# Flamingo block on one core: the last stage's operands transposed by DMA, SBUF to SBUF, instead of by TensorE

**Profiler page.** One profiled execution on the slowest core, in us unless ns is written; L12 is line 12 of the kernel. 1 busy time (PEld: TensorE's weight loads), 2 busy tenths in 40 slices (PEclk: granted clock), 3 DMA queues, 4 the chain that ended last, 5 costly groups with the idle time before them and its releaser, 6 DMA issues. The chain is left out here.

```text
span 2350.6 us, 35529 instructions
## 1 busy us (share of the span) xinstructions
PE 2099.9 (89%) x12062; PEld 1197.9 (51%) x12163; DVE 1558.6 (66%) x2651; ACT 642.5 (27%) x1263; POOL 659.7 (28%) x523
## 2 busy tenths in 40 slices
PE   6862898999699975899999999699999999999998
PEld 1221545555477753566666666344444444444443
DVE  8957666763378863555555563487777777787775
ACT  1112122212266651444344444111111111111110
POOL 4544444242022222443333332011111111111110
PEclk9985899999899996999999999799999999999999
DMA  8746233121377753343333332000000000000000
GB/s 276 239 142 221 89 113 126 45 84 47 128 251 252 254 182 86 108 132 105 114 106 109 107 113 67 30 14 27 27 27 13 27 27 27 18 22 27 27 22 9
DMA packets 134028, 225.51 MB, mean 96 GB/s; under 512 B 20486, under 2 KB 45062, under 8 KB 133968
## 3 DMA queue, kind: packets, MB, share of 16 engines
q1 hardware_dynamic: 111280, 179.54, 23.8%
q10 hardware_dynamic: 12544, 23.66, 3.2%
q0 software_dynamic: 10144, 21.53, 3.0%
HBM read 166.68 MB, written 62.70 MB: 98 GB/s over the span
## 5 line engine op out<-in xcount | busy, mean ns | idle before, releaser
L2079 PE MATMUL bank<-upT,xqT 128*128 128x512 bf16 x1152 | 272.9, 379 | 2.5
L2079 PE MATMUL bank<-gateT,xqT 128*128 128x512 bf16 x1173 | 272.2, 381 | 3.3 <-DVE xqT L2012 1.9
L2102 PE MATMUL bank<-downT,mhT 128*128 128x512 bf16 x1200 | 270.1, 382 | 3.3 <-issue 1.8
L1960 POOL TENSOR_TENSOR hq<-hr,hscale 128x1024 f32<-128x1024 f32 x50 | 95.6, 1912 | 562.8 <-DVE hr L2055 562.8
L1983 ACT ACTIVATE mact<-bank 128x512 f32<-128x512 f32 x100 | 59.8, 598 | 585.7 <-PE bank L2079 585.7
L2102 PEld LDWEIGHTS bank<-downT,mhT 128*128 128x128 bf16 x1200 | 118.0, 98 | 147.2 <-issue 5.8
L2079 PEld LDWEIGHTS bank<-upT,xqT 128*128 128x128 bf16 x1200 | 117.5, 98 | 142.0 <-issue 0.7
L2079 PEld LDWEIGHTS bank<-gateT,xqT 128*128 128x128 bf16 x1200 | 117.8, 98 | 128.7 <-issue 2.8
L1762 PE MATMUL bank<-xgT,wT 128*128 128x400 bf16 x768 | 134.2, 337 | 1.3 <-DVE xgT L1656 1.3
L2040 DVE TENSOR_TENSOR hraw<-mact,bank 128x512 f32<-128x512 f32 x100 | 68.3, 683 | 99.6 <-ACT mact L1983 99.6
L1330 PE MATMUL bank<-xsT,gu 128*128 128x256 bf16 (+1 forms) x1152 | 130.5, 275 | 0.9 <-DVE xsT L1254 0.8
(11 more groups left out here) (263 smaller groups left out, 3839.4 us busy)
## 6 DMA issues: line engine op xcount, KB each, us to landing
crow<-in_ctx SPq DMA_DIRECT2D x32, 512.0 KB, 5.6
arow<-in_ctx ACTq DMA_DIRECT2D x32, 512.0 KB, 3.8
gu_raw<-in_L_ffn_w_gate SPq DMA_DIRECT2D x16, 704.0 KB
gu_raw<-in_L_ffn_w_up SPq DMA_DIRECT2D x16, 704.0 KB
slots_d<-zeros SPq DMA_DIRECT2D x4, 2048.0 KB, 13.7
xs<-slots_d SPq DMA_DIRECT2D x16, 512.0 KB
down_raw<-in_L_ffn_w_down SPq DMA_DIRECT2D x16, 512.0 KB
eout_d<-eo SPq DMA_DIRECT2D x32, 256.0 KB, 2.1
```

What stands on the lines that cost most here:

```text
L1960: pool.tensor_tensor(blocks(hq[:, :]), blocks(hr[:, :]), wide(hscale[:, :], MXB), ALU.mult).then_inc(hdq_done, 1)
L2079: ins = pe.matmul(bank[2 * u + v][:, :], xqT[k][:, a, c, :], w[:, h, c, i0:i0 + D], start=n == 0, stop=n == 11)
L2102: ins = pe.matmul(bank[6][:, :].rearrange("p (r q) -> p r q", r=4), hT[:, a, c, :], downT[:, h, 2 * j + c // 4:16:4, c % 4, :], start=n == ...
```

**Old kernel.**

| | us |
|---|---|
| median of 3 runs (lowest to highest) | 2350.99 (2350.71 to 2351.56) |
| span of the profiled execution | 2350.6 |
| PE, DVE, ACT, POOL busy | 2099.9, 1558.6, 642.5, 659.7 |
| silu, L1983, mean of one | 0.598 |
| product with silu, L2040, mean of one | 0.683 |
| residual add, L2029, mean of one | 1.128 |
| first matmul of consecutive groups: down, rows' transposes, gate | 1913.43, 1918.62, 1919.05 |
| first matmul of consecutive groups: gate, up, hidden transposes, gate | 1919.05, 1921.64, 1924.23, 1925.11 |
| in 1530 to 2330 us (800 us): PE, DVE, ACT, POOL busy | 794.4, 606.7, 118.0, 133.2 |
| in 1530 to 2330 us: granted TensorE clock, DMA share | 1.00, 0.07 |
| normalizing of consecutive tiles begins (L1997) | 1901.16, 1934.43 |

**Reference program.**

```python
def _mx_dequant(t):                      # blocks of 32 along the last dim
    scales = jnp.maximum(max_abs / 448.0, 1e-30)
    q = (blocks / scales[..., None]).astype(jnp.float8_e4m3fn).astype(jnp.float32)
    return (q * scales[..., None]).reshape(rows, feat)
def _mx_linear(x2d, w):
    return _mx_dequant(x2d) @ _mx_dequant(w).T
def _L1_ffn_ref(x, gate_w, up_w, down_w):
    gate = _mx_linear(x2d, gate_w)
    up = _mx_linear(x2d, up_w)
    h = jax.nn.silu(gate) * up
    return _mx_linear(h, down_w)
...
x = x + jnp.tanh(g_ffn[1]) * _L1_ffn_ref(_layernorm(x, axis=-1), ...)
```

**Modification.** Rows and hidden values stay in token layout until they are bf16: ScalarE writes the HI part and GpSimd the LO part into `xb` and `hb`, SBUF to SBUF, and `dma_start_transpose` on SyncE's queue moves them into `xqT` and `hT`. A tile has five such transfers of 128 x 1,024 bf16 (256 KB): one for the rows, four for the hidden halves. TensorE's transposes and the evictions after them are gone. `hq`, `hb` and `hT` have two buffers, and the down product uses banks 6 and 7 in turn. The order on each engine is new; the residual add comes one tile later than before, and ScalarE's HI copy of the second hidden half stands ahead of the next tile's silus.

```diff
         xin = [sb(f"mxin{k}", [P, D]) for k in range(2)]
         xres = [sb(f"mxres{k}", [P, D]) for k in range(2)]
         xn, xr, xm, xq = (sb(n, [P, D]) for n in ("mxn", "mxr", "mxm", "mxq"))
+        xb = [sb(f"mxb{k}", [P, 2, D], BF16) for k in range(2)]
         xqT = [sb(f"xqT{k}", [P, 2, DC, P], BF16) for k in range(2)]
         xamax, xscale, xinv = (sb(n, [P, D // MXB]) for n in ("xamax", "xscale", "xinv"))
         stats, mv, rstd, power = sb("mstats", [P, 6]), sb("mmv", [P, 2]), sb("mrstd", [P, 1]), sb("mpower", [P, 1])
         act_g = [sb(f"mact{k}", [P, D]) for k in range(2)]
-        hraw, hr, hm, hq = (sb(n, [P, HF]) for n in ("hraw", "hr", "hm", "hq"))
+        hraw, hr, hm = (sb(n, [P, HF]) for n in ("hraw", "hr", "hm"))
+        hq = [sb(f"hq{k}", [P, HF]) for k in range(2)]
+        hb = [sb(f"hb{k}", [P, 2, HF], BF16) for k in range(2)]
         hamax, hscale, hinv = (sb(n, [P, HF // MXB]) for n in ("hamax", "hscale", "hinv"))
-        hT = sb("mhT", [P, 2, 8, P], BF16)
-        xin_in, xres_in, out_sent = ([sem(f"{n}{k}") for k in range(2)] for n in (
-            "mxin_in", "mxres_in", "out_sent"))
+        hT = [sb(f"mhT{k}", [P, 2, 8, P], BF16) for k in range(2)]
+        xin_in, xres_in, out_sent, xT_in, hT_in = ([sem(f"{n}{k}") for k in range(2)] for n in (
+            "mxin_in", "mxres_in", "out_sent", "xT_in", "hT_in"))
         dve_c, pool_c, power_set = sem("dve_c6"), sem("pool_c6"), sem("power_set")
         stat_done, rstd_done, xn_done = sem("mstat"), sem("mrstd_done"), sem("mxn_done")
-        xround_done, xdq_done, x_ps, xq_hi, xq_lo = (sem(n) for n in (
-            "xround_done", "xdq_done", "mx_ps", "xq_hi", "xq_lo"))
+        xround_done, xdq_done, xq_hi, xq_lo = (sem(n) for n in ("xround_done", "xdq_done", "xq_hi", "xq_lo"))
         gu_ps, silu_done, h_done = sem("mgu_ps"), sem("msilu"), sem("mh_done")
-        hround_done, hdq_done, hT_ps, hT_hi, hT_lo = (sem(n) for n in (
-            "hround_done", "hdq_done", "mhT_ps", "mhT_hi", "mhT_lo"))
...
+        def dma_count(t, k, each=16):
+            return t * (each // 2) + (each if k == 0 else each // 2)
 
...
+                def turn_rows(t, k):
+                    sp.wait_ge(xq_hi, t + 1)
+                    sp.wait_ge(xq_lo, t + 1)
+                    apart(sp)
+                    if later(t, 2):
+                        sp.wait_ge(gu_ps, 4 * t - 4)
+                        apart(sp)
+                    sp.dma_start_transpose(xqT[k][:, :, :, :].rearrange("p h c s -> p (h c) s"),
+                                           xb[k][:, :, :].rearrange("p h d -> p (h d)")).then_inc(xT_in[k], 16)
+
+                def turn_hidden(t, j):
+                    q = 2 * t + j
+                    sp.wait_ge(hq_hi, q + 1)
+                    apart(sp)
+                    if later(t, 1):
+                        sp.wait_ge(down_ps, q - 1)
+                        apart(sp)
+                    sp.dma_start_transpose(hT[j][:, HI, :, :], hb[j][:, HI, :]).then_inc(hT_in[j], 16)
+                    sp.wait_ge(hq_lo, q + 1)
+                    apart(sp)
+                    sp.dma_start_transpose(hT[j][:, LO, :, :], hb[j][:, LO, :]).then_inc(hT_in[j], 16)
...
+                def part(t, k):
+                    if later(t, 2):
+                        send(t - 2, k)
+                    if later(t, 1):
+                        turn_hidden(t - 1, 1)
+                    if not last_of(t, NT):
+                        turn_rows(t + 1, 1 - k)
+                    if not isinstance(t, int) or t < NT - 3:
+                        sp.wait_ge(xn_done, t + 2)
+                        apart(sp)
+                        load(xin, t + 3, 1 - k, xin_in)
+                    turn_hidden(t, 0)
                 repeat(sp, Steps(sp, None), NT, part, unroll=2, tail=3)
+                send(NT - 2, NT % 2)
+                turn_hidden(NT - 1, 1)
...
+                def rows_lo(t, k):
+                    pool.wait_ge(xq_hi, t + 1)
+                    pool.tensor_tensor(xb[k][:, LO, :], xq[:, :], xb[k][:, HI, :], ALU.subtract).then_inc(xq_lo, 1)
+
+                def hidden(t, j):
+                    q = 2 * t + j
+                    pool.wait_ge(hround_done, q + 1)
+                    pool.tensor_tensor(blocks(hq[j][:, :]), blocks(hr[:, :]), wide(hscale[:, :], MXB),
+                                       ALU.mult).then_inc(hdq_done, 1)
+                    pool.wait_ge(hq_hi, q + 1)
+                    pool.tensor_tensor(hb[j][:, LO, :], hq[j][:, :], hb[j][:, HI, :],
+                                       ALU.subtract).then_inc(hq_lo, 1)
                 rows(0)
-
-                def part(t, _):
...
+                def part(t, k):
+                    if later(t, 1):
+                        hidden(t - 1, 1)
                     if not last_of(t, NT):
                         rows(t + 1)
-                    for j in range(2):
-                        q = 2 * t + j
-                        pool.wait_ge(hround_done, q + 1)
-                        if later(t, 1) or j:
-                            pool.wait_ge(hT_ps, 2 * q)
-                        pool.tensor_tensor(blocks(hq[:, :]), blocks(hr[:, :]), wide(hscale[:, :], MXB),
-                                           ALU.mult).then_inc(hdq_done, 1)
-                repeat(pool, st, NT, part, tail=1)
...
                 def rows_hi(t, k):
-                    act.wait_ge(x_ps, t + 1)
-                    act.activation(xqT[k][:, HI, :, :].rearrange("p c s -> p (c s)"), bank[7][:, :],
-                                   ACT.Copy).then_inc(xq_hi, 1)
-
-                def hidden_hi(q):
-                    for v in range(2):
-                        act.wait_ge(hT_ps, 2 * q + v + 1)
-                        act.activation(hT[:, HI, 4 * v:4 * v + 4, :].rearrange("p c s -> p (c s)"),
-                                       bank[4 + v][:, :], ACT.Copy).then_inc(hT_hi, 1)
+                    act.wait_ge(xdq_done, t + 1)
+                    if later(t, 2):
+                        act.wait_ge(xT_in[k], dma_count(t - 2, k))
+                    act.activation(xb[k][:, HI, :], xq[:, :], ACT.Copy).then_inc(xq_hi, 1)
+
+                def hidden_hi(t, j):
+                    act.wait_ge(hdq_done, 2 * t + j + 1)
+                    if later(t, 1):
+                        act.wait_ge(hT_in[j], 32 * t)
+                    act.activation(hb[j][:, HI, :], hq[j][:, :], ACT.Copy).then_inc(hq_hi, 1)
+
+                def silu(t, j, v):
+                    act.wait_ge(gu_ps, 4 * t + 2 * j + v + 1)
+                    act.activation(act_g[v][:, :], bank[v][:, :], ACT.Silu).then_inc(silu_done, 1)
                 rows_hi(0, 0)
 
                 def part(t, k):
-                    for j in range(2):
-                        q = 2 * t + j
-                        for v in range(2):
-                            act.wait_ge(gu_ps, 2 * q + v + 1)
-                            act.activation(act_g[v][:, :], bank[v][:, :], ACT.Silu).then_inc(silu_done, 1)
-                            if v == 0 and j == 1 and not last_of(t, NT):
-                                rows_hi(t + 1, 1 - k)
-                        if later(t, 1) or j:
-                            hidden_hi(q - 1)
+                    if later(t, 1):
+                        hidden_hi(t - 1, 1)
+                    silu(t, 0, 0)
+                    silu(t, 0, 1)
+                    if not last_of(t, NT):
+                        rows_hi(t + 1, 1 - k)
+                    silu(t, 1, 0)
+                    hidden_hi(t, 0)
+                    silu(t, 1, 1)
                 repeat(act, Steps(act, None), NT, part, unroll=2, tail=1)
-                hidden_hi(2 * NT - 1)
+                hidden_hi(NT - 1, 1)
 
...
+                def gated(t, j, v):
+                    dve.wait_ge(silu_done, 4 * t + 2 * j + v + 1)
+                    dve.tensor_tensor(hraw[:, v * D:(v + 1) * D], act_g[v][:, :], bank[2 + v][:, :],
+                                      ALU.mult).then_inc(h_done, 1)
+
+                def quantized(t, j):
+                    q = 2 * t + j
+                    if later(t, 1) or j:
+                        dve.wait_ge(hdq_done, q)
+                    dve.wait_ge(h_done, 2 * q + 2)
+                    mx_scales(dve, st, hraw[:, :], hamax[:, :], hscale[:, :], hinv[:, :])
+                    mx_round(dve, st, hraw[:, :], hinv[:, :], hr[:, :], hm[:, :])
+                    dve.tensor_tensor(hr[:, :], hr[:, :], hm[:, :], ALU.subtract).then_inc(hround_done, 1)
 
...
                 def add(t, k):
-                    dve.wait_ge(y_ps, t + 1)
+                    dve.wait_ge(down_ps, 2 * t + 2)
                     dve.wait_ge(xres_in[k], dma_count(t, k))
 
                     row = xres[k][:, :].rearrange("p (q r) -> p r q", r=4)
-                    dve.scalar_tensor_tensor(out=row, in0=bank[6][:, :].rearrange("p (r q) -> p r q", r=4),
```

(144 more changed lines are left out.)

**After the run.** The kernel now needs 1.5% less time.

The changed kernel takes 2316.88 us, median of 4 runs (2310.16 to 2318.79), against 2351.27 us before, measured beside it. The ratio is 0.9848, 95% interval 0.9836 to 0.9860: about 34 us less. The profiled execution has a span of 2315.6 us, against 2350.6.

What follows compares the result with a forecast made beforehand. With transposes gone, a loop through VectorE (32.0 us a tile) was to bound the last stage, above TensorE's 31.1. Saving 31 us over 24 tiles, less 6 to 8 at the ends, nets about 24: 2327 us, range 2306 to 2350.

Steps and rivals of the forecast that it cites:

- TensorE's need without transposes: Last stage: with transposes gone, TensorE alone needs six groups of 24 matmuls at 5.18 us, 31.1 us a tile.
- The new loop: Last stage: waits through VectorE, GpSimd and ScalarE close a loop of 32.0 us a tile, nearly as long as before.
- the link: Twice a tile, GpSimd's scaling, ScalarE's copy and the silu take 3.8 us, with VectorE having almost nothing to do.
- the stretch from the normalizing to the next product: The loop's rows part on VectorE, before its next product, counted at 7.22 us a tile.
- The saving over 24 tiles: Last stage: a tile goes from 33.3 to about 32.0 us, saving 31 us over 24 tiles.
- The two ends: First rows and last hidden half pass ScalarE, GpSimd and a DMA before TensorE starts, costing 6 to 8 us.
- The transposing DMAs: Five 256 KB transfers a tile, landing in about 3 us, may take 6.4 us each before they bind.
- The feared 8 us a transfer: Strongest opposing case: 8 us per queued transposing DMA, 40 us a tile, kernel near 2520 us; slower overall had chance 0.18.
- The slack of the hidden halves: Transposed hidden halves have 10 us or more to spare before their product needs them.
- The clock: Last stage: TensorE's granted clock should stay high despite about a microsecond of idle time.

**Why the prediction was right, and where a step was off.**

**The main cause.** The kernel became 34 us faster (2351.27 to 2316.88) because TensorE set the pace of the last stage, and 2.2 us a tile of transposes left it. With 20 idle transposes a tile put back on TensorE, and all the rest of the change kept, the kernel took 2349.28 us, 0.9991 of the time before, and a tile 33.26 us as before. Of the 2.2 us only about 1.5 came out, since a new loop of waits through VectorE, GpSimd and ScalarE, 31.8 us a tile, took over as the limit.

**TensorE's need without transposes, put at 31.1 us a tile: right.** When the new loop was shortened by two edits (ScalarE's last silu ahead of its copy, and GpSimd's LO subtraction cut to 32 columns), TensorE became the whole chain and a tile took 31.13 us.

**The new loop, put at 32.0 us a tile: right to 0.2 us, as errors in its parts partly cancel.** The loop through VectorE, GpSimd's scaling, ScalarE's copy and the silu takes 31.79 us. That it is the limit, and TensorE no longer, is shown by leaving out a third of the down product: TensorE was then idle for 29.7 us in ten tiles and a tile still took 31.86 us. The parts: the link in which VectorE waits for GpSimd's scaling, the copy and the silu was put at 3.8 us, twice a tile, and measured 3.60 and 3.67 us; the stretch from the normalizing to the next product was put at 7.22 us and measured 6.83 (1924.02 to 1930.85), as VectorE waited 1.07 us for GpSimd's root instead of 1.46. Missed was that one product of VectorE (the scaling by the inverse, 1,024 columns) takes 1.69 instead of 1.22 us when GpSimd's subtraction for the rows overlaps its start.

**The saving over 24 tiles, put at 31 us: right.** Measured between the first gate matmuls of tiles 0 and 24: 32.3 us.

**The two ends, put at 6 to 8 us against the change: wrong in the net.** The step was that the first rows and the last hidden half now pass ScalarE, GpSimd and a DMA before TensorE can start. These handovers cost 5.1 us, a little less than said: from the first normalizing to the first gate matmul 13.25 us (1487.72 to 1500.97) instead of 11.10 (1488.44 to 1499.54), and from the end of VectorE's last quantizing to the last down product 8.45 us (2294.69 to 2303.14) instead of 5.51 (2332.64 to 2338.15). What the step left out is that the new order also moves work away from the end. One down product, 5.2 us, now stands behind the last gate and up products, where it runs while VectorE quantizes the last half; two groups of four transposes, 0.9 us, left that stretch; and VectorE no longer evicts before the last quantizing, 1.0 us. The last tile up to its last silu took 26.10 us, not 32.15. So the ends gave 2.7 us (1.4 - 6.0 + 1.9) instead of costing 7: 9.7 us, nearly all of the difference between the 2327 us of the forecast and the 2316.88 measured. (In the 1.4 lie 0.7 us that the stage began earlier.) This account is read from the starts in the two traces; no run changes the place of that down product alone.

**The transposing DMAs: right in the landing, too high in the slack.** Their landing was assumed to be about 3 us and was 3.1; with nine transfers a tile instead of five the kernel took 2317.33 us, against 2316.88. The feared 8 us a transfer did not come. The slack of the hidden halves was put at 10 us or more. The LO part of one is issued at 1912.74 and its down product starts at 1920.53, 7.8 us later; less the 3.1 us to landing, about 4.7 us were to spare. That was enough here, so this error cost the forecast nothing. The Trainium skill, Advanced Engine Details and Errata, section X-Bar Transpose (TRN2), states that DMA transposes on trn2 are as fast as regular DMAs. By time to landing this case's trace nearly agrees: 3.1 us against 2.7 for the plain load of 256 KB in the same profile. By time of the DMA engines it does not, and the measurement decides: three plain transfers of 256 KB a tile made a DMA share of 0.08, about 0.027 each, while five transposing ones added 0.22, 0.044 each, and four more added 0.17.

**The clock: right.** The granted clock stayed at 1.00 (2.4 GHz) in the middle of the stage, although TensorE had 5.6 us of idle time in 320.

**What to carry to other kernels.**

Work taken off the limiting engine pays only down to the next loop of dependences: add that loop up, from rows, with every engine it passes, before counting the full amount. 2.2 us a tile were taken off here and about 1.5 came out. Price the last tile by its own order of work, not only by its handovers: a product moved under another engine's work was worth 5.2 us here by the traces. When an operation is moved to an engine beside VectorE, look at what VectorE does in the same microseconds.

**What the runs showed of the hardware.**

- GpSimd can hold VectorE up. A VectorE operation on 128 x 32 fp32 values, SBUF to SBUF, takes 0.18 us alone; started 0.25 us after a GpSimd subtraction of 2.12 us, it ended 0.05 us after it, 1.92 us long. With that subtraction cut to 0.25 us, the operation took 0.18 us again and the tile 31.13 instead of 31.41 us. A VectorE product with both inputs in SBUF that started 0.54 us after a GpSimd subtraction of 1.15 us took 1.69 instead of 1.22 us. A VectorE reduction, 1911.71 to 1912.93, beside a GpSimd subtraction from 1910.55 to 1912.68 kept its 1.22 us. The Trainium skill, SBUF — State Buffer, section Who interferes with whom, states that the two engines share a port pair as an exclusive lock: a VectorE operation in a two-port mode, which a tensor_scalar can enter, is blocked for the whole of a GpSimd instruction issued before it, one with two SBUF inputs contends with a GpSimd instruction that reads SBUF, and a reduction never contends on trn2. The trace agrees for the small operation and for the reduction. The product was delayed too; it ended 0.14 us sooner than if it had begun its 1.22 us only when GpSimd was done (1934.03).
- A transposing DMA of 128 x 1,024 bf16 occupies SyncE's issuing for 1.23 us, a plain one of 256 KB for about 0.35 us, and lands in 3.0 to 4.1 us. It moves in small packets: 266,029 - 134,028 = 132,001 more packets for 125 transfers, 1,056 each, some 250 bytes a packet. Nine of them a tile put the DMA share at 0.47.
- The length of one wait does not settle what clock is granted after it. With a third of the down product left out, TensorE was idle for 29.7 us of 320, at most 3.1 us at a time, and the mean granted clock was 0.97. That mean mixes stretches: after one wait of 3.11 us the clock stayed at 1.00 (1930 to 1933 us), after another of 3.12 us it was 0.61 in the mean from 1963 to 1967 us, and twelve matmuls took 4.45 us instead of 2.76:

```profile
1930.06 2.76 PE L2113 MATMUL bank<-gateT,xqT 128*128 128x512 bf16 x12 [3.11 <-DVE hraw L2065]
...
1961.91 4.45 PE L2113 MATMUL bank<-gateT,xqT 128*128 128x512 bf16 x12 [3.12 <-DVE hraw L2065]
```
